# Scan passes of a state space layer: the gate's products in another bank, the copy of the scan input behind VectorE's first product, the statistics one scan later

### What is the reference?

```python
def _mamba_block(h, in_w, cw, cb, xp_w, dtp_w, dtp_b, A_log, Dp, out_w):
    x, z = jnp.split(jnp.einsum('bld,ed->ble', h, in_w), 2, axis=-1)     # 512 tokens, 256 channels each
    x = silu(causal depthwise convolution of x over 4 tokens + cb)
    x_dbl = jnp.einsum('bld,ed->ble', x, xp_w)                           # 64 + 16 + 16
    dt = jax.nn.softplus(jnp.einsum('blr,dr->bld', x_dbl[..., :64], dtp_w) + dtp_b)
    Bc, Cc = x_dbl[..., 64:80], x_dbl[..., 80:]
    A = -jnp.exp(A_log)
    def step(hstate, inp):                                               # over the tokens
        dt_i, B_i, C_i, x_i = inp
        hstate = jnp.exp(dt_i[..., None] * A) * hstate + (dt_i * x_i)[..., None] * B_i[:, None, :]
        return hstate, jnp.einsum('bdn,bn->bd', hstate, C_i)
    ...
    y = (ys + Dp * x) * jax.nn.silu(z)
    return jnp.einsum('ble,de->bld', y, out_w)
...
for i in range(4):
    residual = hs + residual if residual is not None else hs
    hs = _mamba_block(_layer_norm(residual, norm_w[i], norm_b[i]), ...)
```

### What was edited?

The products of the gate are written to the bank that will hold the dt of the same pass (and holds the u of the pass before), and no longer wait for the silu of x; they wait for the copy of that u and for VectorE's last input from it. The dt products no longer wait for silu(z); the last softplus step does. VectorE's first input of a scan waits for u alone; the copy of u waits for this input, and stands behind two decays in ScalarE's order. In VectorE's order the statistics come behind scan 2 instead of ahead of it, root and norm behind scan 3, and input 6 ahead of scan 6 instead of behind scan 7.

```diff
--- before.py
+++ after.py
@@ -1097,14 +1097,14 @@
     ("conv", 0), ("conv", 1), ("gate", 0), ("rank", 0), ("sums", 2), ("sums", 3), ("dt", 0), ("sums", 4), ("sums", 5),
     ("sums", 6), ("sums", 7), ("sums", 8), ("sums", 9), ("sums", 10), ("sums", 11), ("sums", 12), ("sums", 13))
 SCALAR_ORDER = (
-    ("keep", 0), ("decay", 0), ("decay", 1), ("decay", 2), ("decay", 3), ("decay", 4), ("add", 0), ("root", 0),
+    ("decay", 0), ("decay", 1), ("keep", 0), ("decay", 2), ("decay", 3), ("decay", 4), ("add", 0), ("root", 0),
     ("decay", 5), ("norm", 0), ("turn", 0), ("decay", 6), ("decay", 7), ("decay", 8), ("decay", 9), ("decay", 10),
     ("x", 0), ("z", 0), ("tables", 0), ("decay", 11), ("rank", 0), ("decay", 12), ("decay", 13), ("mag", 0),
     ("decay", 14), ("relu", 0), ("over", 0), ("decay", 15), ("small", 0), ("square", 0), ("under", 0), ("big", 0),
     ("log", 0))
 VECTOR_ORDER = (
-    ("input", 0), ("scan", 0), ("scan", 1), ("join", 0), ("input", 1), ("input", 3), ("stats", 0), ("scan", 2),
-    ("root", 0), ("norm", 0), ("scan", 3), ("scan", 4), ("scan", 5), ("scan", 6), ("scan", 7), ("input", 6),
+    ("input", 0), ("scan", 0), ("scan", 1), ("join", 0), ("input", 1), ("input", 3), ("scan", 2), ("stats", 0),
+    ("scan", 3), ("root", 0), ("norm", 0), ("scan", 4), ("scan", 5), ("input", 6), ("scan", 6), ("scan", 7),
     ("scan", 8), ("scan", 9), ("scan", 10), ("scan", 11), ("scan", 12), ("scan", 13), ("scan", 14), ("scan", 15),
     ("soft", 0), ("soft", 1), ("soft", 2), ("soft", 3), ("u", 0))
 POOL_ORDER = (
@@ -1541,6 +1541,7 @@
         m, s = self.m, self.s
         if what == "keep":
             a.wait_ge(self.f["u"], k + 1)
+            a.wait_ge(s["input_v"], k * len(VECTOR_MADE) + 1)
             if k >= 2:
                 a.wait_ge(s["input_g"], (k - 1) * len(POOL_MADE))
             a.activation(m.u_kept[:, k % 2], u_of(m, k), ACT.Copy).then_inc(s["kept"], 1)
@@ -1564,7 +1565,10 @@
     def scan_vector(self, v, k, what, n):
         m, s = self.m, self.s
         if what == "input":
-            v.wait_ge(s["kept"], k + 1)
+            if n == VECTOR_MADE[0]:
+                v.wait_ge(self.f["u"], k + 1)
+            else:
+                v.wait_ge(s["kept"], k + 1)
             self.make_input(v, k, n, u_of(m, k)).then_inc(s["input_v"], 1)
         if what == "scan":
             self.scan(v, k, n)
@@ -1702,10 +1706,13 @@
                                  m.h_t[:, at + tap:at + tap + CH], start=(tap == 0), stop=(tap == DC - 1))
             last.then_inc(f["conv"], 1)
         if what == "gate":
-            pe.wait_ge(f["x_silu"], NCH * (k + 1))
+            pe.wait_ge(f["h"], k + 1)
+            if k >= 1:
+                pe.wait_ge(self.s["kept"], k)
+                pe.wait_ge(self.s["input_v"], k * len(VECTOR_MADE))
 
             for c in range(NCH):
-                last = pe.matmul(self.half(WIDE, c), m.w.in_w[:, layer, DI + c * P:DI + (c + 1) * P],
+                last = pe.matmul(step_of(m, k)[:, c], m.w.in_w[:, layer, DI + c * P:DI + (c + 1) * P],
                                  m.h_t[:, PAD + at:PAD + at + CH], start=True, stop=True)
             last.then_inc(f["gate"], 1)
         if what == "rank":
@@ -1716,7 +1723,6 @@
             last.then_inc(f["ranked"], 1)
         if what == "dt":
             pe.wait_ge(f["rank_out"], k + 1)
-            pe.wait_ge(f["z_silu"], k + 1)
             for c in range(NCH):
                 pe.matmul(self.half(WIDE, c), m.w.dtp_w[:, layer, c * P:(c + 1) * P], m.rank[:], start=True, stop=True)\
                     .then_inc(f["dt_raw"], 1)
@@ -1754,8 +1760,7 @@
             a.wait_ge(f["gate"], k + 1)
             if k >= CHUNKS:
                 a.wait_ge(self.s["gated"], k - CHUNKS + 1)
-            a.activation(m.zs[:, :, cols], self.chip.bank[:, WIDE, :].rearrange("p (c t) -> p c t", c=NCH),
-                         ACT.Silu).then_inc(f["z_silu"], 1)
+            a.activation(m.zs[:, :, cols], step_of(m, k), ACT.Silu).then_inc(f["z_silu"], 1)
         if what == "rank":
             a.wait_ge(f["ranked"], k + 1)
             a.activation(m.rank[:], self.half(NARROW, 0)[0:DR], ACT.Copy).then_inc(f["rank_out"], 1)
@@ -1845,8 +1850,7 @@
             v.scalar_tensor_tensor(e, e, SERIES[3], m.relu[:], ALU.mult, ALU.add).then_inc(step, 1)
         if i == 3:
             v.wait_ge(f["logged"], k + 1)
-            if k >= 1:
-                v.wait_ge(self.s["kept"], k)
+            v.wait_ge(f["z_silu"], k + 1)
             v.scalar_tensor_tensor(step_of(m, k), big, m.w.log_small[:], e, ALU.subtract, ALU.add).then_inc(f["dt"], 1)
 
     def scan_input(self, v, k):
```

### Where does the old version spend its time?

How to read it: one execution, slowest core, us unless ns; L and a number is a source line. 1 busy time by engine, 2 the same in 40 slices (tenths; PEclk the granted TensorE clock), 3 DMA queues, 4 the chain that set the end, 5 groups by cost and what they waited for, 6 DMA issues and landing times. The chain is left out here.

```text
span 643.3 us, 6839 instructions; the slowest of 8 cores (625.7 to 643.3 us)
## 1 busy us (share of the span) xinstructions
PE 417.2 (65%) x1568; PEld 257.9 (40%) x1568; DVE 480.8 (75%) x1227; ACT 310.0 (48%) x695; POOL 280.7 (44%) x165
## 2 busy tenths in 40 slices
PE   6499899599694348677777978888787630000322
PEld 3288788358343224344434444454543220000111
DVE  5477787358564297888789797989789569998655
ACT  1467676124133658576775858586766130000012
POOL 6305300060050069597877769696969210001000
PEclk9578788678696869788897777878786865555555
DMA  4692000000000343508080443517080000000000
GB/s 103 192 292 71 3 1 3 1 0 1 1 1 1 101 162 98 166 19 245 1 253 10 112 152 75 190 19 244 3 259 3 1 1 10 8 5 8 0 1 9
DMA packets 24588, 45.42 MB, mean 71 GB/s; under 512 B 8042, under 2 KB 14307, under 8 KB 24419
## 3 DMA queue, kind: packets, MB, share of 16 engines
q1 hardware_dynamic: 22723, 43.84, 23.4%
q10 hardware_dynamic: 1824, 1.14, 0.9%
HBM read 42.49 MB, written 0.39 MB: 67 GB/s over the span
## 5 line engine op out<-in xcount | busy, mean ns | idle before, releaser
L1528 PE MATMUL bank<-m_read,ident 128*128 128x512 f32 x256 | 141.4, 710 | 25.0 <-POOL m_read L1639 24.9
L1639 POOL TENSOR_TENSOR m_read<-m_state,m_c_rep 128x1024 f32<-128x1024 f32 x62 | 144.7, 2351 | 26.8 <-DMA m_c_rep<-m_rows 12.3
L1560 ACT ACTIVATE bank<-bank,w_a 128x256 f32<-128x256 f32 (+1 forms) x256 | 101.7, 453 | 24.9 <-DVE m_state L1609 17.0
L1582 POOL TENSOR_TENSOR m_inp<-m_u_kept,m_b_rep 128x1024 f32<-128x1024 f32 x32 | 75.1, 2348 | 59.4 <-DMA m_b_rep<-m_rows 28.4
L1528 PEld LDWEIGHTS bank<-m_read,ident 128*128 128x128 f32 x256 | 56.4, 227 | 94.3 <-issue 62.9
L1609 DVE TENSOR_TENSOR_SCAN m_state<-bank,m_state,m_inp 128x256 f32<-128x256 f32 x128 | 84.9, 730 | 10.3 <-ACT bank L1560 8.8
L1600 DVE TENSOR_TENSOR_SCAN m_state<-bank,m_inp 128x512 f32<-128x512 f32 x64 | 74.5, 1208 | 18.2 <-ACT bank L1560 17.8
L477 DVE TENSOR_REDUCE s_top<-bank 128x1 f32<-128x512 f32 x64 | 43.9, 686 | 12.7 <-PE bank L427 12.7
L560 ACT ACTIVATE s_prob<-bank,s_shift 128x512 f32<-128x512 f32 x64 | 44.0, 687 | 16.4 <-DVE s_shift L484 16.3
L458 PE MATMUL bank<-s_probt,s_vpad 128*128 128x128 f32 x320 | 50.3, 316 | 0.0
L2239 PE MATMUL bank<-db_follow,db_below 77*77 77x512 f16 x2 | 1.3, 633 | 72.0 <-DVE db_follow L2182 70.0
(11 more groups left out here) (438 smaller groups left out, 795.9 us busy)
## 6 DMA issues: line engine op xcount, KB each, us to landing
m_b_rep<-m_rows SPq DMA_DIRECT2D x32, 512.0 KB, 7.6
m_c_rep<-m_rows SPq DMA_DIRECT2D x32, 512.0 KB, 11.4
w_taps<-in_mb_conv SPq DMA_DIRECT2D x1, 2048.0 KB
w_in_w<-in_mb_in SPq DMA_DIRECT2D x1, 1024.0 KB
s_k<-kparts SPq DMA_DIRECT2D x6, 128.0 KB, 2.5
w_out_w<-in_mb_out SPq DMA_DIRECT2D x1, 512.0 KB
s_q<-qparts SPq DMA_DIRECT2D x3, 128.0 KB, 2.3
s_q<-qparts ACTq DMA_DIRECT2D x3, 128.0 KB, 3.6
```

Of the source, the lines that this page charges most:

```text
L1528: done = pe.matmul(self.chip.bank[:, SUM, :], self.chip.ident[:], m.read[:, q % READS, n % PAIR].rearrange("p c t -> p (c t)"), start=(n = ...
L1560: last = a.activation(self.half(DECAY + at % DECAYS, c)[:, first:], step_of(m, k)[:, c, first:], ACT.Exp, scale=m.w.a[:, k // CHUNKS, c, n ...
L1582: return eng.tensor_tensor(lanes(m.inp[:, q % INPUTS]), u.unsqueeze(1).broadcast_to([P, PAIR, NCH, CH]), over_channels(m.b_rep, p), ALU.mult)
L1639: return eng.tensor_tensor(m.read[:, q % READS], lanes(m.state[:, p]), over_channels(m.c_rep, p), ALU.mult)
```

### How long did it take before?

| | |
|---|---|
| time, median of 3 runs | 631.29 us (630.71 to 632.91) |
| the profiled execution: span of the slowest core (of 8: 625.7 to 643.3) | 643.3 us |
| busy: VectorE, TensorE, ScalarE, GpSimd | 480.8, 417.2, 310.0, 280.7 us |
| first and last start of the copy of u (8 times) | 224.1 and 474.5 us |
| GpSimd's inputs (L1582), 32 of | 2348 ns |
| GpSimd's products with C (L1639), 62 of | 2351 ns |
| VectorE's inputs (L1582), 32 of | 1213 ns |
| ScalarE's decays (L1560), 256 of | 453 ns |

### What was expected?

VectorE was taken to carry the chain in eight scan passes of about 36 us; at most 3.26 us a pass, 22.8 us over seven, plus some 2 us, three quarters kept (18 us): 613 us, range 606 to 621 us.

### Faster or slower?

New time over old: 1.0219, so slower.

| | before | changed |
|---|---|---|
| time, median of 4 runs | 632.1 us | 646.3 us |
| ratio, 95% interval | | 1.0219 (1.0193 to 1.0245) |
| profiled execution: time of the run, span of its slowest core | see above | 645.03 us, 643.2 us |

The kernel is slower by 2.2%, some 14 us. Waits and the durations of VectorE and GpSimd inside a pass can be compared; those of TensorE hang on its clock. Every wait that the prediction counted is gone, and others have come.

A forecast was written before the change was run, and what follows sets the result against it.

The forecast's parts named there:

- wait that the prediction counted: Per pass: VectorE for the copy of u 0.66 us, VectorE before the statistics 1.17, gate's products on TensorE 1.43.
- The first product of a scan reads u at once: Start of every scan: VectorE's 0.66 us wait for ScalarE's copy of u goes, 5.3 us over 8 times.
- The copy of u ends 1.6 us later, and GpSimd absorbs it: GpSimd's first input is delayed; with 28.2 us of operations in a pass of 36, that should be absorbed.
- The prediction's strongest way to a higher time: GpSimd's late start runs through its inputs and reads, costs more than the gate's move gives; ends near 633 us.
- A scan ahead of the statistics fills 1.17 us, and the decays come earlier: VectorE's 1.17 us idle before the statistics is filled by a scan; ScalarE's decays before the table load come as much earlier.
- The gate's products leave the path: TensorE, between silu of x and rank products: 1.43 us a pass goes, about 1.2 us expected; ScalarE follows.
- The sum: At most 3.26 us a pass, 22.8 us over seven passes, plus some 2 us; three quarters taken, 18 us.
- the quarter that was allowed: Leak from the convolution's end, partial sums ahead of dt and late rows for GpSimd; three quarters kept, 18 us.

### Why was the prediction wrong?

The main cause of the 14 us: two operations of VectorE on 128x2 elements, each with both tensor inputs in SBUF, lasted 2.25 and 2.21 us in place of 0.16 us, because GpSimd's products of 2.34 us, which read SBUF, were running; each stood until GpSimd's operation had ended (0.02 us behind it). ScalarE's wait for the shift grew from 5.2 to 36.7 us. With VectorE's order alone changed the kernel took 658.7 us, 26.8 us more than before; with everything changed and GpSimd's third input made to wait for the shift it took 620.3 us, 26.0 us less than 646.3. By the Trainium skill, page "SBUF — State Buffer", section "Who interferes with whom", a VectorE instruction with two SBUF inputs contends with a GpSimd instruction that reads SBUF, and the one that comes second is blocked until the first has ended. The traces agree: the statistics, with one input, took 0.46 us from 333.23 on while GpSimd's product ran from 331.93 to 334.28.

Step by step:

- **The first product of a scan reads u at once, 0.66 us eight times.** Right: with the copy of u put first again the changed kernel took 651.4 us, 5.1 us more.
- **The copy of u ends 1.6 us later, and GpSimd absorbs it.** Right in what the runs could tell: the early copy made the kernel slower, and holding GpSimd back even more made it faster. The prediction's strongest way to a higher time, GpSimd's late start, was the wrong one.
- **A scan ahead of the statistics fills 1.17 us, and the decays come earlier.** This is the step that failed. The idle time was filled, though it had stood in only three passes of the slowest core (3.1 us) and five of core 0 (5.3 us) where the prediction took all seven (8.2 us). But the step moved scan 3 ahead of root and norm without asking whom scan 3 releases. It releases GpSimd's input 5, which used to wait until the four small operations were over; so the small operations were moved from GpSimd's pause into its busy time. The trace of before held the warning: two of the 32 such operations on its slowest core lasted 2.26 and 2.09 us, in passes in which GpSimd had waited some 3.5 us for C's rows and so was late with input 4:

```profile
376.73 2.35 POOL L1582 TENSOR_TENSOR m_inp<-m_u_kept,m_b_rep 128x1024 f32<-128x1024 f32 x1
...
377.00 2.09 DVE L1828 SCALAR_TENSOR_TENSOR mf_tmp<-mf_moments,mf_rstd 128x2 f32<-128x2 f32 x1
```

- **The gate's products leave the path, 1.43 us in a pass, of which 1.2 us were expected.** Half right. With VectorE's new order in both kernels the move gave 7.3 us (658.7 to 651.4), somewhat less than the 8.4 us of seven passes. With the old order it gave nothing: with the gate's part alone the kernel was 0.4% slower than before (633.9 us). Two things stand against it in the trace. The move needs input 6, VectorE's last product, ahead of scan 6; ScalarE waited for that scan, and on core 0 the silu of x came 1.25 us later behind the shift (9.60 us for 8.35, mean of seven passes). The prediction put this at nothing. And TensorE stood idle up to 4.25 us ahead of the rank products and then ran at half its clock: from the silu of x to the magnitude this kernel won 0.45 us in a pass against before (7.33 to 6.88), where with the new order and at full clock the move won 1.27 us (6.93 to 5.66). How the loss divides between the two was not measured by a run.
- **The sum.** With the collision taken away the kernel gained 11.6 us, against 18 us predicted and 24.8 us counted as the bound. So more leaked than the quarter that was allowed, even without the collision. Two terms were too good by the traces: the idle time ahead of the statistics by 2.9 to 5.1 us, and input 6 ahead of scan 6, at nothing. No run takes them apart in that kernel.

That the gate's move pays only with the new order, and the new order only with GpSimd held back, means that the parts can't be priced one by one. Restoring the old order of statistics, root and norm alone gave 629.0 us, where 615 to 622 us had been expected by adding the parts.

### What carries over to other kernels?

When an operation is moved ahead of another, list what its completion releases on the other engines, and see whether that runs into what now comes behind it; a short operation with two SBUF inputs can take as long as the SBUF-reading GpSimd operation that it meets, and a chain of dependent ones pays it again for each. A single long outlier among short operations (0.13 us usually, 2.09 us once) is a price list for the reordering. And when the first products behind an idle time are moved ahead of it, the next ones take their place and their clock: with the gate's products gone from there, the rank products started at half the clock (2.02 us, 1.10 us at full clock).

### What did the runs show of the hardware that was not expected?

- A 0.16 us operation took 2.2 us, in pairs: the third small operation ended at 337.77, 0.02 us after GpSimd's; the fourth, which depends on it, started at 337.86, when GpSimd's next had started at 337.71, and waited for the whole of that as well.
- GpSimd's operations themselves did not grow: 2351 ns and 2348 ns before, 2352 and 2344 ns after (means of the page). All of the delay was VectorE's.
- After an idle time of 4.25 us TensorE's granted clock was 0.50 over the next 5.35 us, in which it was busy throughout; 1.00 before the gap.
